# Two-layer edge convolution: the turned node rows handled in halves of 384 columns instead of one block of 768

### Which function is being tuned?

```python
def _edgeconv(x, src, dst, wa, ba, g, be, rm, rv, wb, bb):
    x_i = x[dst]
    x_j = x[src]
    m = jnp.concatenate([x_i, x_j - x_i], axis=-1)
    m = jax.nn.relu(m @ wa.T + ba)
    m = (m - rm) * (g * jax.lax.rsqrt(rv + BN_EPS)) + be
    m = m @ wb.T + bb
    return jax.ops.segment_sum(m, dst, num_segments=x.shape[0])

h = _edgeconv(x, src, dst, w1a, b1a, g1, be1, rm1, rv1, w1b, b1b)
h = jax.nn.relu(h)
h = h / jnp.maximum(jnp.linalg.norm(h, axis=-1, keepdims=True), NORM_EPS)
h = _edgeconv(h, src, dst, w2a, b2a, g2, be2, rm2, rv2, w2b, b2b)
out = _layernorm(x + h, axis=-1)
```

### What does the change do?

The rounding copy on ScalarE, the subtraction on VectorE and the semaphores between them go by halves. TensorE signals each half of the turned rows, and does all three products of the first half before those of the second, with the product that needs the subtraction last. The number of products and of weight loads is the same.

```diff
                 def load(i, slot):
                     if exists(i, 2):
-                        sp.wait_ge(L["xt_ps"], i - 1)
+                        sp.wait_ge(L["xt_ps"], (i - 1) * HALVES)
...
                         for t in range(TILES):
                             last = nc.tensor.transpose(ps_x[:, s, t * PN:(t + 1) * PN],
                                                        x_in[:, slot, s, t * C:(t + 1) * C], ident[0:PN, 0:PN])
-                    last.then_inc(L["xt_ps"], 1)
+                        last.then_inc(L["xt_ps"], 1)
...
-                    pe.wait_ge(L["xh_made"], i + 1)
-                    pe.wait_ge(L["xl_made"], i + 1)
-                    for w, k in ((0, 0), (0, 1), (1, 0)):
-                        for s in range(HALVES):
+                    for s in range(HALVES):
+                        pe.wait_ge(L["xh_made"], i * HALVES + s + 1)
+                        for w, k in ((0, 0), (1, 0), (0, 1)):
+                            if k == 1:
+                                pe.wait_ge(L["xl_made"], i * HALVES + s + 1)
                             last = nc.tensor.matmul(ps_u[:, s, 0:SUB], wl_part[:, n, w, :],
                                                     x_part[:, slot, k, s * SUB:(s + 1) * SUB],
-                                                    start=(w + k == 0), stop=(w == 1))
+                                                    start=(w + k == 0), stop=(k == 1))
                     last.then_inc(L["u_ps"], 1)
...
-                    act.wait_ge(L["xt_ps"], i + 1)
-                    nc.scalar.activation(x_part[:, slot, 0, :].rearrange("p (s c) -> p s c", s=HALVES),
-                                         ps_x[:, :, 0:SUB], ACT.Copy).then_inc(L["xh_made"], 1)
+                    for s in range(HALVES):
+                        act.wait_ge(L["xt_ps"], i * HALVES + s + 1)
+                        nc.scalar.activation(x_part[:, slot, 0, s * SUB:(s + 1) * SUB], ps_x[:, s, 0:SUB],
+                                             ACT.Copy).then_inc(L["xh_made"], 1)
...
-                    dve.wait_ge(L["xh_made"], i + 1)
-                    V.tensor_tensor(x_part[:, slot, 1, :].rearrange("p (s c) -> p s c", s=HALVES), ps_x[:, :, 0:SUB],
-                                    x_part[:, slot, 0, :].bitcast(F32).rearrange("p (s c) -> p s c", s=HALVES),
-                                    ALU.subtract).then_inc(L["xl_made"], 1)
+                    for s in range(HALVES):
+                        dve.wait_ge(L["xh_made"], i * HALVES + s + 1)
+                        V.tensor_tensor(x_part[:, slot, 1, s * SUB:(s + 1) * SUB], ps_x[:, s, 0:SUB],
+                                        x_part[:, slot, 0, s * SUB:(s + 1) * SUB].bitcast(F32),
+                                        ALU.subtract).then_inc(L["xl_made"], 1)
```

### Where does the old version spend its time?

How to read it: one execution, slowest core, us unless ns; L and a number is a source line. 1 busy time by engine, 2 the same in 40 slices (tenths; PEclk the granted TensorE clock), 3 DMA queues, 4 the chain that set the end, 5 groups by cost and what they waited for, 6 DMA issues and landing times.

```text
span 1757.0 us, 46348 instructions
## 1 busy us (share of the span) xinstructions
PE 1623.0 (92%) x14455; PEld 1482.1 (84%) x14455; DVE 1536.4 (87%) x6342; ACT 1228.4 (70%) x2631; POOL 1062.1 (60%) x1095
## 2 busy tenths in 40 slices
PE   0079999999999999999988999999999999999995
PEld 0069999899988999999977999999999999999995
DVE  5979999999998888888876999999999999999996
ACT  1036666666666666666655888888888888888886
POOL 6366666666666666666636665666566666666661
PEclk9999999999999999999998999999999999999998
DMA  4135555555555555555545777777777777777774
GB/s 95 19 101 169 174 172 167 161 173 168 171 163 168 167 174 172 171 172 171 169 131 184 236 233 232 238 232 237 229 239 233 233 234 233 237 232 232 236 234 138
DMA packets 216388, 330.85 MB, mean 188 GB/s; under 512 B 30447, under 2 KB 198641, under 8 KB 216360
## 3 DMA queue, kind: packets, MB, share of 16 engines
q1 hardware_dynamic: 181671, 259.50, 46.7%
q0 software_dynamic: 34688, 71.06, 15.7%
HBM read 227.42 MB, written 103.02 MB: 188 GB/s over the span
## 4 chain that ended last, share of the span: by engine, by line
PE 90%; DVE 5%; DMA 2%; issue 1%; ACT 1%; SPq 1%; POOL 0%; DVEq 0%; POOLq 0%
PE ps_z L559 19%; PE ps_u L535 18%; PE ps_z L566 15%; PE ps_x L519 10%; PE ps_e L527 7%; PE ps_g L514 7%; PE ps_e L546 7%; PE ps_e L528 6%; PE ps_e L543 2%; DMA all_next_i<-in_dst_dram 1%; DVE packed L842 1%; DVE largest L836 1%; POOL gathered L435 0%; DVE x_part L902 0%; DVE squares L929 0%
## 5 line engine op out<-in xcount | busy, mean ns | idle before, releaser
L435 POOL DMA_INDIRECT gathered<-in_x_dram,edge_idx x524 | 527.3, 1006 | 312.8 <-PE ps_g L514 150.8
L435 POOL DMA_INDIRECT gathered<-h_dram,edge_idx x524 | 495.1, 945 | 328.6 <-PE ps_g L514 170.6
L559 PE MATMUL ps_z<-wp,act_t 128*128 128x128 f32 x3144 | 438.1, 276 | 0.5 <-ACT act_t L653 0.3
L559 PEld LDWEIGHTS ps_z<-wp,act_t 128*128 128x128 f32 x3144 | 393.6, 192 | 1.4 <-ACT act_t L653 1.4
L566 PE MATMUL ps_z<-msg_part,onehot 128*128 128x128 bf16 x4716 | 349.2, 220 | 0.6 <-DVE msg_part L922 0.6
L535 PE MATMUL ps_u<-x_part,wl_part 128*128 128x384 f32 x1572 | 340.8, 352 | 8.1 <-DVE x_part L902 8.1
L675 ACT ACTIVATE y_out<-y_sum,shift,rinv 128x128 f32<-128x128 f32 x786 | 342.8, 490 | 0.9 <-DVE shift L981 0.9
L535 PEld LDWEIGHTS ps_u<-x_part,wl_part 128*128 128x128 f32 x1572 | 263.9, 189 | 83.5 <-issue 83.4
L566 PEld LDWEIGHTS ps_z<-msg_part,onehot 128*128 128x128 bf16 x4716 | 308.4, 98 | 7.1 <-DVE onehot L910 0.6
L902 DVE TENSOR_TENSOR x_part<-ps_x,x_part 128x768 fp32r<-128x768 f32 x262 | 250.8, 957 | 50.0 <-ACT x_part L638 43.4
L651 ACT ACTIVATE msg_part<-ps_e 128x256 bf16<-128x256 f32 x262 | 100.4, 383 | 235.4 <-PE ps_e L546 226.7
(11 more groups left out here) (126 smaller groups left out, 2146.9 us busy)
## 6 DMA issues: line engine op xcount, KB each, us to landing
x_in<-in_x_dram SPq DMA_DIRECT2D x131, 384.0 KB
h_dram<-y_out SPq DMA_DIRECT2D x131, 384.0 KB, 2.6
x_in<-h_dram SPq DMA_DIRECT2D x131, 384.0 KB, 4.4
res_in<-in_x_dram SPq DMA_DIRECT2D x131, 384.0 KB
out_dram<-y_out SPq DMA_DIRECT2D x131, 384.0 KB, 2.7
gathered<-in_x_dram,edge_idx POOLq DMA_INDIRECT x524
gathered<-h_dram,edge_idx POOLq DMA_INDIRECT x524
all_src_i<-in_src_dram SPq DMA_DIRECT2D x1, 488.3 KB
```

Source lines behind the costliest of these rows:

```text
L435: nc.gpsimd.indirect_dma_start(out=gathered[:, slot, k, :], out_offset=None, in_=IN[L.n], in_offset=bass.IndirectOffsetOnAxis(ap=edge_idx[ ...
L559: nc.tensor.matmul(ps_z[0:PN, s, t * C:(t + 1) * C], act_t[:, slot, at:at + PN], wp[:, n, :], start=(t == 0), stop=False)
```

### What were the times without the change?

| what | value |
|---|---|
| time, median of 3 | 1757.52 us (1757.51 to 1758.49) |
| the profiled execution: time, span | 1758.97 us, 1757.0 us |
| TensorE (PE) busy, share of the span | 1623.0 us, 92% |
| its weight loads (PEld) | 1482.1 us, 84% |
| VectorE (DVE) | 1536.4 us, 87% |
| ScalarE (ACT) | 1228.4 us, 70% |
| chain that ended last: share of PE, of DVE | 90%, 5% |
| weight loads of the node products L535 | x1572, 189 ns each; idle before them 83.5 us, put down to "issue" |
| PE waiting at L535 for the subtraction L902 | 8.1 us in all, in 5 places |

### What happened to the run time?

The kernel now needs 2.4% less time.

The kernel after takes 1716.12 us (median of 4 runs, 1715.72 to 1717.88), against 1758.01 us before on the same chip: a ratio of 0.976 (95% interval 0.975 to 0.977), 41.9 us less. The profiled execution has a span of 1714.5 us.

The account below looks back on a forecast made before the run. The prediction took TensorE to set the pace, with a wait for the subtraction inside its busy time. Hiding about a third of the weight load, 0.06 us a step, gave 15 us with both layers' fill: 1742 us, 1706 to 1760 us in 8 of 10 cases.

Parts of the forecast that it names:

- TensorE waits inside its own busy time: Three-product group on the turned rows: first weight load starts 0.12 us after VectorE's subtraction ends, after 0.27 us of idle loader.
- the part of the weight load that would be hidden: Turned-row products: the 0.19 us load can run under the preceding product; wholly hidden 50 us, taken as 15 us.
- a third: Share of the turned-row load's gain expected, 0.06 us a step, since part of the gap may belong to operand type change.
- VectorE gives part of it back in the searching steps: Edge-searching steps: VectorE gets 0.15 us more a step with only 4% room, so part of the gain is lost there.
- The forecast's way to a slower kernel: Gap stays whole and VectorE's extra 0.15 us limits the 64 searching steps, adding 10 us: 1767 us; slower had chance 0.14.
- the first half being ready sooner: Turned rows: first half ready after one 384-column copy (0.49 us), subtraction some 0.55 us later; products start up to 0.7 us sooner.

### Why was the prediction right in direction and wrong in size?

The main cause: before, TensorE waited in every step for VectorE's subtraction ahead of the first of the six products on the turned rows, and the weight load of that product started too late to be hidden under the product ahead of it. With whole blocks kept and only that wait moved behind the four products that do not need the subtraction, the kernel took 1716.68 us; with the same kernel and the wait put back, 1758.36 us. The change does the same and takes 1716.12 us, against 1758.01 us before.

- **That TensorE waits inside its own busy time: right.** The prediction read a wait into rows that show TensorE busy for 100 of 100 us: in a step of the kernel before, the subtraction ended at 701.24, the weight load started at 701.36, and the loader had been idle for 0.27 us. With whole blocks and the wait moved, the load starts at 704.25, before the subtraction ends at 704.37. The loader's idle time ahead of these six products, 83.5 us in all, fell to 19.6 us by the change.
- **The term of the sum that failed: the part of the weight load that would be hidden.** It set 262 x 0.19 = 50 us for a wholly hidden load, and then took a third, 0.06 us a step or 15 us. Measured were 0.14 us a step in the first layer and 0.18 us in the second, 42 us in all, so nearly the whole 0.19 us. The term also had the wrong form. What a step loses is the time by which the load starts too late: before, it started 0.46 us (first layer) and 0.49 us (second) after the matmuls ahead of it began, and after, 0.22 us. A start at 0.29 us cost as little as one at 0.22 us, and from 0.33 us on, an estimate from five such instants in the traces, every further delay was lost in full.
- **Why a third was taken.** Ahead of the next group's load, that of the constant rows, the loader is idle for 0.16 us although its input is ready, and the prediction let the gap ahead of the six products have the same cause in part, a change of operand type that nothing could remove. After the change that second gap stands at 42.2 us in all as before, while the first one has shrunk to 0.05 us a step, across a change of type from fp32 to fp32r that takes place as before. So the change of type does not make the first gap, and the second was no measure for it. What makes the second is open: with the wait for the messages moved ahead of the product before it, its 0.16 us fell to 0.095 us while 0.07 us appeared at the product that now had to wait.
- **That VectorE gives part of it back in the searching steps: wrong.** The prediction let VectorE's added time in the 64 steps that also search for edges eat part of the gain. The added 0.14 us a step is there (2 x 549 ns against 957 ns), but 100 us of searching steps hold 920 matmuls after and 906 before, the gain of the other steps of that layer, with VectorE busy for 98.31 of 100 us. There was room for it, if little. The forecast's way to a slower kernel, 1767 us, rested on this and on the gap staying whole, and neither came.
- **What the prediction did not separate.** It gave the gain to the first half being ready sooner. It did not weigh that the product which needs the subtraction now goes last. Halves with all waits kept ahead of the first product gave 1731.04 us, two thirds of the gain, since the subtraction can begin behind half a copy; the late wait with whole blocks gave all of it. The order of the products by halves, alone, gave 1758.68 us.

The Trainium skill, "TensorE: Matmul & The Clock Gate", section "Step-by-step: what each phase is for", says that TensorE pulls weight loads ahead of matmuls in flight, so that the next weights load while a product runs. The trace after agrees: the load at 704.10 begins 0.22 us after the two matmuls ahead of it did and 0.02 us behind the end of the load before it. A wait ahead of that load that is met too late takes this from it: with the wait there, 1758.36 us, without it, 1716.68 us.

### What carries over to other kernels?

On a TensorE that looks fully busy, put three instants side by side for each group that has a wait: the end of the releaser, the start of the first weight load and the end of the load before it. A load that starts a constant 0.11 to 0.12 us behind its releaser, as in both layers here, is waiting, however "busy" the row. How much that costs is told by when the products ahead of it began, and not by the loader's idle time alone. Then ask first whether the products that need the late operand can go last in their accumulation, with their wait directly ahead of them: here that cost no instruction and brought, alone, as much as together with splitting the work of two other engines (1716.68 and 1716.12 us). Splitting helps where a following engine can start on the first part. Two cures of one wait need not add up: alone they brought 42 and 28 us here, together 42 us.

### What did the runs show that was not expected?

- A wait that costs some 0.16 us a step is invisible in TensorE's busy time (100.00 of 100.00 us before and after) and nearly so in the list of waits (8.1 us in 5 places, against 83.5 us of loader idle put down to "issue"). The matmuls' ends in the rows are modelled, so that neighbouring ones overlap.
- The loader's idle time is not all lost. With the halves alone, the end of the subtraction came 0.17 us sooner in the first layer, and that gained the whole 0.14 us a step, though the load still started 0.12 us behind its releaser and later than in the changed kernel (0.29 against 0.22 us after the matmuls ahead of it began). In the second layer 0.12 us sooner gained 0.075 us a step. The idle time ahead of the six products was then 49.4 us in all, most of it in the second layer.
- A load of 128 columns took 188 to 195 ns ahead of the fp32 and fp32r products, 142 ns ahead of the fp32 transposes, and 95 to 98 ns in bf16. The same page of the Trainium skill, section "LDWEIGHTS (loading the stationary operand)", gives a load's time as its number of columns over 1.2 GHz, which makes an estimate of 107 ns here. The rows agree roughly for bf16 and differ for fp32 and fp32r, where the measurement decides.
